# Splitting the maxima and ending both layer norms on GpSimd, with causal masks applied in pairs

**Trace summary.** One profiled execution on the slowest core, in us unless ns is written; L12 is line 12 of the kernel. 1 busy time (PEld: TensorE's weight loads), 2 busy tenths in 40 slices (PEclk: granted clock), 3 DMA queues, 4 the chain that ended last, 5 costly groups with the idle time before them and its releaser, 6 DMA issues.

```text
span 617.2 us, 14706 instructions
## 1 busy us (share of the span) xinstructions
PE 539.1 (87%) x4350; PEld 357.9 (58%) x4350; DVE 490.3 (79%) x1981; ACT 314.3 (51%) x744; POOL 308.8 (50%) x517
## 2 busy tenths in 40 slices
PE   6488798988999999999999999999977997999732
PEld 3122254635566556656656767667757996986421
DVE  3499899887999999899899979878913872769773
ACT  3106665554766666667666656684742452532100
POOL 5404645555354566657873656364782523144431
PEclk9776799878999989999999999999997996999985
DMA  5882231355435455453674465543463698861111
GB/s 166 227 237 74 85 93 36 112 168 167 116 105 153 116 151 155 136 156 102 194 187 129 120 213 161 165 121 106 133 175 112 180 290 277 260 202 28 45 34 36
DMA packets 74670, 88.31 MB, mean 143 GB/s; under 512 B 9824, under 2 KB 56928, under 8 KB 74592
## 3 DMA queue, kind: packets, MB, share of 16 engines
q1 hardware_dynamic: 67408, 77.74, 43.5%
q0 software_dynamic: 3584, 7.35, 3.9%
q10 hardware_dynamic: 3600, 2.30, 1.4%
HBM read 66.11 MB, written 20.84 MB: 141 GB/s over the span
## 4 chain that ended last, share of the span: by engine, by line
PE 52%; DVE 17%; issue 9%; another core or an unknown queue 6%; DMA 5%; ACT 4%; SPq 3%; POOL 1%; ACTq 0%; DVEq 0%
PE ps L1407 13%; PE ps L1269 10%; PE ps L1313 9%; PE ps L1419 7%; DVE sums L1526 4%; PE ps L1324 2%; PE ps L1255 2%; ACT probs L1117 2%; DMA stack<-parts_scratch 2%; DVE acc L1706 2%; PE ps L1429 1%; PE ps L1391 1%; DVE gate L1658 1%; DMA parts_scratch<-parts 1%
## 5 line engine op out<-in xcount | busy, mean ns | idle before, releaser
L1526 DVE CUSTOM_DVE_ANT_0 sums<-ps,mask_sb 128x384 bf16<-128x384 f32 (+3 forms) x512 | 218.1, 483 | 24.2 <-PE ps L1269 20.2
L1117 ACT ACTIVATE probs<-ps 128x512 f32<-128x512 f32 x320 | 170.8, 609 | 52.6 <-PE ps L1269 49.2
L1051 POOL TENSOR_SCALAR_AFFINE_SELECT probs<-probs 128x256 f32<-128x256 f32 (+1 forms) x320 | 114.0, 369 | 126.9 <-ACT probs L1117 120.6
L1269 PE MATMUL ps<-stack 64*128 64x256 bf16 (+3 forms) x1024 | 118.5, 315 | 19.8 <-DMA stack<-parts_scratch 8.5
L1407 PE MATMUL ps<-xgT,w_tile 128*128 128x128 f32 x672 | 94.1, 288 | 2.8 <-issue 1.5
L1407 PEld LDWEIGHTS ps<-xgT,w_tile 128*128 128x128 f32 x672 | 84.9, 200 | 9.7 <-issue 7.9
L1658 DVE SCALAR_TENSOR_TENSOR gate<-th,ps 128x256 f32<-128x256 f32 x116 | 48.3, 416 | 48.7 <-ACT th L1181 45.4
L1269 PEld LDWEIGHTS ps<-stack 64*128 64x128 bf16 x1024 | 42.5, 96 | 76.1 <-issue 17.6
L1073 POOL DMA_INDIRECT yg<-rows_out,slot x56 | 53.8, 962 | 64.3 <-DVE acc L1706 35.4
L1313 PE MATMUL ps<-probs,va 128*32 128x512 f32 (+3 forms) x1024 | 82.4, 465 | 3.2 <-POOL probs L1051 1.8
L1181 ACT ACTIVATE th<-ps 128x256 f32<-128x256 f32 x116 | 45.1, 391 | 57.5 <-PE ps L1407 42.6
(11 more groups left out here) (119 smaller groups left out, 706.9 us busy)
## 6 DMA issues: line engine op xcount, KB each, us to landing
w_tile<-in_experts SPq DMA_DIRECT2D x92, 384.0 KB
stack<-parts_scratch SPq DMA_DIRECT2D x106, 128.0 KB
parts_scratch<-parts SPq DMA_DIRECT2D x16, 384.0 KB
xg<-rows_in SPq DMA_DIRECT2D x18, 256.0 KB
rows_out<-y_routed SPq DMA_DIRECT2D x61, 64.0 KB
rows_in<-zeros SPq DMA_DIRECT2D x14, 192.0 KB, 3.0
x_t<-in_x SPq DMA_DIRECT2D x8, 256.0 KB
x_r<-in_x SPq DMA_DIRECT2D x8, 256.0 KB
```

Of the source, the lines that this page charges most:

```text
L1051: pool.affine_select(out=area, in_=area, compare_op=ALU.is_ge, fill=0.0, base=0, pattern=pattern, channel_multiplier=-1).then_inc(masked, 1)
L1117: act.activation(probs[:, (s * NB + v) % PRING, :], bank("scores", s, v), ACT.Exp, scale=SCALE)\
L1269: return pe.matmul(into[:, at:at + width], here[:, stationary, at_s:at_s + P], here[:, moving, at_m:at_m + width], start=True, stop=True)
L1526: ins = dve.tensor_tensor_reduce(sums[:, use % 2, at:at + w], bank("max", s, u)[:, at:at + w], mask_sb[:, S - w:S], -1.0, 3.0e38, ALU.add, ...
```

**Old kernel.**

| what | value |
|---|---|
| median of three runs | 617.65 us |
| the profiled execution | 618.95 us, span 617.2 us |
| TensorE busy | 539.1 us (87%) |
| VectorE busy | 490.3 us (79%) |
| ScalarE busy | 314.3 us (51%) |
| GpSimd busy | 308.8 us (50%) |
| chain that ended last | TensorE 52%, VectorE 17%, issue 9%, DMA 5% |
| mean granted clock of TensorE | 0.923 |

**Reference program.**

```python
def _layernorm(x, axis=-1, eps=1e-05):
    m = jnp.mean(x, axis=axis, keepdims=True)
    v = jnp.var(x, axis=axis, keepdims=True)
    return (x - m) / jnp.sqrt(v + eps)
...
    q, k = _apply_rope(q), _apply_rope(k)
    scores = jnp.einsum('bhqd,bhkd->bhqk', q, k) / dk ** 0.5
    scores = jnp.where(causal, scores, -jnp.inf)
    attn = jax.nn.softmax(scores, axis=-1)
    out = jnp.einsum('bhqk,bhkd->bhqd', attn, v)
    out = out.swapaxes(1, 2).reshape(B, S, D)
    attention = jnp.einsum('bsi,io->bso', out, Wo)
...
    shared_out = jnp.einsum('tsh,shd->td', jax.nn.silu(sg) * su, sw2)
    logits = xf @ router_w.T + experts_bias
    rw, sel = jax.lax.top_k(logits, K)
    rw = jax.nn.softmax(rw)
    cw = (jax.nn.one_hot(sel, E) * rw[..., None]).sum(axis=1)
    eo = jax.nn.silu(g) * u
    moe_out = jnp.einsum('te,teh,ehd->td', cw, eo, w2)
...
    x = _layernorm(x + attention(x))
    x = _layernorm(x + shared_out + moe_out)
```

**Change tried.** GpSimd instead of VectorE splits the maxima, out of a copy in SBUF that ScalarE makes (mT), since the transposed maxima lie in PSUM. GpSimd, which already computed the reciprocal roots, also does the subtract and multiply of both layer norms. The masks of two banks are made in one call of one or two instructions, and the values wait for pairs. The first norm's sum is written over x_r instead of a tile of its own; the second norm is written over acc, and stored from there. The planner's tables have new values, so the order of work on all engines and the choice of banks differ too.

```diff
-            def mask_unit(s, v):
-                pool.wait_ge(*drained("scores", s, v))
...
-                pool.affine_select(out=area, in_=area, compare_op=ALU.is_ge, fill=0.0, base=0,
-                                   pattern=pattern, channel_multiplier=-1).then_inc(masked, 1)
+            def mask_pair(s, w):
+                for n in range(2):
+                    pool.wait_ge(*drained("scores", s, 2 * w + n))
+                blocks = PAIR_UNITS[w % NU]
+                gap = blocks[-1][2]
+                runs = {0: [(0, S, 2)], S // 2: [(0, S // 2, 4)]}.get(gap, [(0, gap, 2), (S, gap, 2)])
+                for at, step, count in runs:
+                    area = probs[:, (s * NB + 2 * w) % PRING + at // S, 0:P]
+                    area = bass.AP(area.tensor, area.offset, [list(area.ap[0]), [step, count], [1, P]])
+                    ins = pool.affine_select(out=area, in_=area, compare_op=ALU.is_ge, fill=0.0, base=0,
+                                             pattern=[[0, count], [1, P]], channel_multiplier=-1)
+                ins.then_inc(masked, 1)
+
+            def split_max(s, half):
+                k = 2 * s + half
+                pool.wait_ge(*drained("max_rows", s, half))
+                if k > 0:
+                    pool.wait_ge(max_in, 48 * k)
+                pool.tensor_copy(mparts[:, 0, :], mT[:, :]).then_inc(max_chain, 1)
+                pool.wait_ge(max_chain, 3 * k + 1)
+                pool.tensor_tensor(mrest[:, :], mT[:, :], mparts[:, 0, :], ALU.subtract).then_inc(max_chain, 1)
+                pool.wait_ge(max_chain, 3 * k + 2)
+                pool.tensor_copy(mparts[:, 1, :], mrest[:, :]).then_inc(max_chain, 1)
+                pool.wait_ge(max_chain, 3 * k + 3)
+                pool.tensor_tensor(mparts[:, 2, :], mrest[:, :], mparts[:, 1, :], ALU.subtract).then_inc(max_parts, 1)
+
+            def layernorm_end(rows, src, m, ve, rs, rstd_sem, n, dst, dst_sem):
+                pool.tensor_tensor(rs[:, rows], ve[:, rows], minus_half[:, rows], ALU.pow).then_inc(rstd_sem, 1)
+                pool.wait_ge(rstd_sem, n + 1)
+                for t in range(rows.start, rows.stop):
+                    pool.tensor_scalar(dst[:, t, :], src[:, t, :], m[:, t, 0:1], rs[:, t:t + 1],
+                                       ALU.subtract, ALU.mult).then_inc(dst_sem, 1)
...
+            def copy_max_rows(s, half):
+                act.wait_ge(*filled("max_rows", s, half))
+                if s + half > 0:
+                    act.wait_ge(max_parts, 2 * s + half)
+                act.activation(mT[:, :], bank("max_rows", s, half)[0:HH * T, 0:P], ACT.Copy).then_inc(free("max_rows", s, half), 1)
...
-                pe.wait_ge(masked, s * NB + UPG * (g + 1))
+                pe.wait_ge(masked, (s * NB + UPG * (g + 1)) // 2)
...
-                link(dve.tensor_tensor(r1[:, :, :], x_r[:, :, :], bank("out", s, 0).rearrange("p (t d) -> p t d", t=T), ALU.add),
+                link(dve.tensor_tensor(x_r[:, :, :], x_r[:, :, :], bank("out", s, 0).rearrange("p (t d) -> p t d", t=T), ALU.add),
...
             def layernorm2_stats(s, c):
+                if s > 0:
+                    dve.wait_ge(normed, T * s)
```

More of the change, by code:

```diff
@@ L28 @@
 SORTED = [[0], [1, 2], [3, 4], [5, 6]]
[L32 to L43, removed]
@@ L46 @@
-PHASES = 12
[L47 to L109, removed]
[34 rows of a table removed]
-         ("pool", "gather"): (-33.88, -157.77, -227.11, -217.43, -202.59, -215.11, -102.14, -30.3, -171.07, -318.16,
-         -166.09, -212.45),
-         ("pool", "ln1"): (174.59, 26.16, -3.88, -124.34, -93.73, -62.72, 41.82, 65.38, 110.82, 123.7, -99.89, 88.85),
-         ("pool", "ln2"): (96.48, -104.51, -130.46, -88.47, -181.52, 127.14, 209.21, 188.39, 410.85, -0.93, -30.71,
-         -44.16),
-         ("pool", "low"): (265.29, 142.7, 393.68, 365.86, 144.66, 68.78, 163.7, 193.59, 401.09, 547.92, 353.79,
-         298.9),
-         ("pool", "rest"): (471.68, 433.66, 723.24, 633.72, 412.92, 458.27, 564.11, 577.11, 594.71, 594.07, 588.69,
-         638.72),
-         ("pool", "rope"): (-151.6, -49.37, -245.0, -8.51, 244.63, 176.82, -17.11, -137.37, -70.15, 226.07, -101.7,
-         -17.25),
-         ("pool", "scatter"): (-46.82, 99.31, 36.28, 118.16, 61.78, -46.98, 80.69, 264.16, 121.73, 117.7, 88.69,
-         40.84),
-         ("pool", "scores"): (-0.74, -96.81, -205.51, -110.39, -171.56, -203.59, 141.91, 76.77, 67.21, 56.62, -11.24,
-         4.66),
-         ("pool", "shared_rows"): (-125.36, -263.99, -242.97, -161.9, -488.49, -254.25, -163.15, -135.97, -77.73,
-         225.59, 169.35, -12.71),
-         ("sp", "fill"): (128.14, 9.67, 109.17, 50.67, 239.55, 214.96, 206.58, 6.5, -116.13, -41.68, -121.4, 214.29),
-         ("sp", "load_residual"): (151.04, 142.13, 62.11, 6.02, 90.61, 198.92, 416.75, 466.31, 226.24, 129.86, -56.85,
-         -168.9),
-         ("sp", "load_rows"): (-76.59, -118.86, 82.33, -17.74, -245.8, -259.77, -332.25, -65.45, 78.82, -116.87,
-         -269.15, -175.08),
-         ("sp", "load_x"): (-374.25, -222.66, -473.69, -360.64, -250.57, -267.39, -267.66, -292.4, -325.23, -323.99,
-         -338.78, -228.98),
-         ("sp", "maxima"): (15.1, -211.01, -248.14, -98.94, -168.97, -8.13, -56.21, -128.5, -225.52, -136.38, -195.65,
-         -139.84),
-         ("sp", "out_rows"): (-208.46, -135.36, -309.7, -111.13, -230.94, -125.96, -112.11, -12.14, -37.43, 24.51,
-         -3.57, 236.32),
-         ("sp", "stack"): (221.96, 55.46, 114.86, 454.27, 425.89, 209.69, 46.61, 223.13, 203.51, 525.09, 470.39,
-         273.03),
-         ("sp", "store_parts"): (-101.61, -131.66, -90.88, -75.29, -30.85, 73.26, -151.68, -44.65, -3.25, -33.24,
-         319.46, 220.94),
-         ("sp", "store_rows"): (101.98, -6.01, 101.41, 139.7, 247.75, 202.72, 110.75, 147.06, 56.66, 142.88, -21.88,
-         33.4),
-         ("sp", "tables"): (-594.81, -453.33, -314.6, -383.5, -215.88, -326.68, -107.5, -223.81, -352.82, -359.89,
-         -353.98, -391.18),
-         ("sp", "weight"): (-82.3, 157.95, 93.15, 156.47, 9.89, 36.12, 68.36, 234.45, 36.15, 196.93, 69.13, 23.08)}
@@ new lines @@
+AT = dict(weight_ahead=51.3698, tables=-23.8485, fill=-121.0853, fill_step=25.6308, routed0=10.2323, routed1=1.4843,
+          routed2=187.9402, stay=0.0235, values=-4.1326, v=35.7102, rows1=3.644, maxima1=-73.4825, heads_T0=4.0233,
+          heads_T1=-119.5327, out_T=14.4291, out=-62.4089, ln1_stats=14.3197, ln1=-25.1875, x1_T=30.7752,
+          router=51.1332, weights=5.1055, load_residual=51.6443, load_x=-76.435, x_T=-60.8956, project0=-53.2655,
+          project1=-48.4306, rope=-33.1202, rest=49.2254, low=-62.8327, store_parts=-134.5146, stack0=-93.4614,
+          stack1=-93.3392, rows0=-3.9583, maxima0=-74.1193, count=-59.9155, rank=-69.2977, scatter=182.9799,
+          scatter_step=0.9378, shared=24.9249, shared_step=3.147, routed=54.5877, margin=0.8909, apart=0.3935,
+          T=-1.6017, tanh=20.861, glu=-33.9813, down=-17.1301, stored=-39.9851, weight_late=62.1503, gather=-7.6513,
+          gather_step=0.0736, combine=21.1196, lull_from=-58.2295, lull_to=-51.0218, lull=0.2537,
+          routed_last_but_one=-11.6611, routed_last=1.5989, apart_last=0.0333, gather_last=30.2149,
+          gather_step_last=4.9125, combine_last=41.3032, dense=-7.6444, dense_step=3.2632, dense_tanh=25.9897,
+          dense_glu=-26.9549, dense_down=74.0419, dense_mix=47.8787, dense_weight=-97.3775, dense_weight_step=13.8285)
@@ L185 @@
             out_T=(490, 630), out=(970, 1160), x1_T=(490, 660), router=(880, 1060), count=(470, 560), rank=(2450, 2550),
-            T=(110, 290), gate=(910, 1080), down=(460, 620), dense_gate=(1720, 1880), dense_down=(1800, 1960), dense_end=(460, 620), score_pair=(235, 410), max_pair=(235, 410)),
+            T=(110, 290), gate=(910, 1140), down=(460, 690), dense_gate=(1720, 1880), dense_down=(1800, 1960), dense_end=(460, 620), score_pair=(235, 410), max_pair=(235, 410)),
     act=dict(x_T=(490, 620), rope=(960, 1080), rest=(960, 1080), store_last=(600, 3600), stack_first=(635, 3200), v=(490, 620), values=(490, 620), out=(490, 620),
-             x1_T=(490, 620), weights=(110, 220), T=(160, 300), tanh=(275, 410), dense_tanh=(490, 620), down=(173, 300), scores=(480, 620)),
-    dve=dict(project=(1200, 1310), max=(690, 800), max_rows=(1085, 1180), rope=(1160, 1250), rest=(1160, 1250),
-             low=(1160, 1280), heads_T=(803, 910), ln1_stats=(2120, 2260), ln1=(1030, 1140), router=(1955, 2060),
+             x1_T=(490, 620), weights=(110, 220), T=(160, 300), tanh=(275, 410), dense_tanh=(490, 620), down=(173, 300), scores=(480, 680), max_rows=(170, 300)),
+    dve=dict(project=(1200, 1310), max=(690, 800), rope=(1160, 1250), rest=(1160, 1250),
+             low=(1160, 1280), heads_T=(803, 910), ln1_stats=(2120, 2260), router=(1955, 2060),
              weights=(490, 600), count=(560, 660), rank=(1480, 1590), glu=(790, 900), dense_glu=(1280, 1400), mix=(1140, 1260), mix_end=(280, 400), combine=(2340, 2340),
```

(89 more changed lines are left out.)

198 lines of the change are left out of this document (150 added, 48 removed), and 34 rows, old and new, of the table LATER.

**Forecast.** TensorE was taken to bound the middle, VectorE close behind. Regained idle time of 8 to 12 us, less 1 us for pair masks and the end, was put as 617.65 - 10, giving 607.5 us, range 594 to 619.

**After the run.** The edit cost 1.6% of the run time.

The kernel became slower: 626.69 us (median of 10 runs, 623.67 to 629.48) against 617.11 us (10 runs), a ratio of 1.0155 with a 95% interval of 1.0121 to 1.0190, or 9.6 us. The profiled execution after took 625.11 us, with a span of 623.3 us. One more run after, of 633.21 us, counts as slow (over 1.5% above the fastest run of its kernel) and is left out.

A forecast was written before the change was run, and what follows sets the result against it.

The forecast's parts named there:

- the price of a norm on GpSimd: Norms and splits moved to GpSimd: VectorE's 42 us become say 50 us there, at similar or somewhat longer durations.
- what TensorE was waiting for: TensorE's idle time, some 30 us: with VectorE's queue 42 us lighter, a quarter to a third returns, 8 to 12 us.
- The rival: GpSimd's queue: pair masks, splits or norms stuck behind scatters or gathers cost about 16 us, ending at 624; chance 0.13.
- The end: End of the kernel: norms on GpSimd cost about half a microsecond, within the 1 us taken off.
- Pair masks: Masks on GpSimd, made in pairs: fewer and larger instructions save about 18 us of its time in all.
- ScalarE's copies: ScalarE gains sixteen copies of 32 rows for the split maxima, by estimate under 5 us.
- The new order of the work: On all engines: the changed order adds a few microseconds of either sign.

**Why the prediction was wrong.**

The forecast was 607.5 us, 10 us faster, in a range of 594 to 619; the kernel took 626.69 us, 9.6 us slower than the 617.11 us before (ratio 1.0155, 1.0121 to 1.0190).

**The main cause is the two norms' subtract and multiply on GpSimd.** With them alone put back on VectorE, all else as in the changed kernel, it took 621.06 us, ratio 1.0059: 0.96% or 5.9 us of the 9.6 us come back (3 to 9 us by the intervals), though VectorE then has 20.9 us more to do. With them alone moved to GpSimd in the old kernel, in its old order, it took 623.14 us, 1.31% slower (0.68 to 1.95). What costs is their duration: with each norm done twice on GpSimd, one of the two results unused, the kernel took 663.73 us. The causal masks stand behind the norms in GpSimd's queue, and TensorE needs the masks for the products with the values. At one spot TensorE waited 0, 2.04 and 5.13 us for the masks with the norm off GpSimd, there once, and there twice. In total it waited 1.8 us for masks before, 6.9 us after and 20.5 us with the norms doubled. With the norm off GpSimd, TensorE instead waited there for VectorE, in pieces of 0.59, 0.22 and 0.21 us. The wait of 2.04 us cost more than its length, as TensorE's clock fell behind it: the same 32 products took 3.92 us at a granted clock of 0.58, and 2.36 us at 1.00 where the norm was off GpSimd.

**The step that failed first: the price of a norm on GpSimd.** The forecast took all of the moved work at similar or somewhat longer durations, 42 us on VectorE becoming 50, and put what this does to the masks behind it at nothing; it took 1 us off in all, for masks in pairs and for the end. The splits did behave so (22.4 us on GpSimd against 21.3 us). A norm tile took 0.79 to 0.82 us on GpSimd where VectorE took 0.35 to 0.46 us, so the norms were 51.3 us instead of 21.4, and the moved work 73.7 us. One norm tile on VectorE took 2.40 us, which makes half of what lifts the mean there to 0.46 us; by the medians (787 to 791 against 340 to 342 ns) both norms are 2.3 times as long on GpSimd. The Trainium skill, GPSIMD Engine Reference, in its opening calls the Vector engine roughly 2× faster at ordinary elementwise arithmetic. The norms here agree with that (1.8 and 2.3 times by the means), and the small splits of 32 rows do not (1.0 to 1.5 times the usual durations on VectorE). Section 4.1 of the same page of the Trainium skill puts the factor of about 2 at operations with two inputs and has those with one input at roughly line rate. The norm, with one tile and two numbers per row as inputs, does not agree with that at 2.3 times.

**The step that failed second: what TensorE was waiting for.** The forecast held that VectorE's load was behind TensorE's idle time, and that a quarter to a third of some 30 us would come back for 42 us less. (That share is 7.5 to 10 us, and less the 1 us taken off it is 6.5 to 9, where the forecast used 10.) In the trace before, of 78.1 us in which TensorE was idle, waits for VectorE make 20.3 us: 9.3 for the maxima, 6.1 for the experts' hidden values and only 2.2 for the split that was moved. With the splits on GpSimd and the masks in pairs alone, in the old order, VectorE was freed of 17.3 us and the kernel took 615.07 us against 614.98, a ratio of 1.0016 (0.9979 to 1.0053): no gain clear of the noise. In that kernel's trace the waits for VectorE are 12.5 us, 7.8 less, but those for the maxima's parts, which now come by way of ScalarE and GpSimd, rose from 3.6 to 6.9 us, those for masks from 1.8 to 3.7 us, and those for ScalarE from 5.7 to 7.0 us. VectorE's share of busy time, 79% and over 90% in the middle, said how full it was and not how late others were because of it. The kernel takes the maxima three half sequences ahead of the scores that use them, which leaves VectorE room; that this is the reason is my reading, the missing gain is measured.

**The rival came near in its number and had the wrong item at the head of the queue.** The forecast's strongest way to the other side was that pair masks, splits or norms get stuck behind scatters and gathers of about 1 us in GpSimd's in-order queue, sixteen times at the splits, for 16 us and an end at 624 us; slower by over 1% got 13%. The queue was the right place, but what stood at its head were the norms (3.13 us for four tiles, 1.05 us for their root), and the masks were behind them; at the splits, with pair masks, nothing was lost (615.07 us against 614.98). That 624 lies close to 626.69 is luck in part. The loss was held unlikely because GpSimd was only half busy. But its idle time lies where it waits for ScalarE's exponentials (88.6 us ahead of the masks after), and then several masks come due together, seven at the spot above, right ahead of TensorE's need of them.

**The end was undersized.** Half a microsecond was taken off for the norms at the end. From the last variance to the last norm's end the trace shows 3.6 us, against 1.4 us before: 2.2 us. With only the last sequence's norm back on VectorE it was 1.1 us, and the kernel took 624.43 us, a ratio of 1.0143 with an interval too wide (1.0067 to 1.0219) to price it by time.

**What held.** Pair masks saved 19.9 us of GpSimd's time (114.6 to 94.7; forecast 18), and ScalarE's copies took 4.2 us (forecast under 5).

**The new order of the work** was forecast as a few microseconds of either sign. It is worth more, and to the good: with the whole move made in the old order the kernel took 637.59 us, 3.24% slower, against 1.55% with the new order. Part of that may lie in the places of the moved items, which no plan made, and in the buffers, which stayed separate. Each order is fitted to its placement: with norms and splits both put back on VectorE in the new order it took 639.1 us. The planner of the new order counts 2.25 us for a root and four norms (ln1=(2250, 2320) in its table), where the trace shows 1.05 + 3.13 us. Whether a plan with the true duration would hide the norms wasn't tried.

**Open.** After the norms are back, 0.59% (0.22 to 0.97) or 3.6 us is left. It wasn't split further between the new order and the rest. Also open in part is where the 11 us arise that norms and splits cost together on GpSimd in the old order, beyond what each costs alone. The waits of that kernel name both the masks (10.0 us) and the maxima's way into the stack (10.7 us), and TensorE's own instructions take 545.2 us in it, against 540.1 us with the norms alone moved and 537.0 us with the splits alone. How the 5.9 us of the norms divide between waits and the lower clock behind them is known for the one spot alone; over the whole span TensorE was busy 538.1 us with the norms on GpSimd and 538.6 us without.

**What to carry to other kernels.**

Before work is moved off a busy engine, look for who waits for that engine and for which of its results; here the moved splits ended 2.2 us of TensorE's waits, and taking them away gained nothing, as their detour cost waits of its own. A half-idle engine that works in order is no free place: what counts is what stands behind the new work in its queue, and who needs that next. Price the moved instruction by a row of the same operation and shape on the target engine, as the factor differs: here 2.3 for a norm tile by the medians and 1.0 to 1.5 for the steps of a split. A wait of TensorE can cost more than its idle time, so look at the granted clock behind it. To test one part of a change in a kernel whose order is planned, pin the order and move only that part, since each order fits its own placement.

**What the runs showed of the hardware.**

TensorE's granted clock fell behind a wait. Behind 2.04 us of waiting for masks it was 0.58 over the next 3.87 us, and behind 5.13 us, in the kernel that does each norm twice, 0.50 over the next 4.2 us, which is the lower of its two levels (1.2 and 2.4 GHz). With the norms back on VectorE the waits in the 5 us ahead of the same products were of 0.59 us at most, and the clock stayed at 1.00.

A short instruction of VectorE took eight times its usual time while GpSimd worked on two inputs in SBUF. The split's last step took 280 ns in the median on VectorE before, but once 2.33 us. Before, VectorE's and then GpSimd's timeline at that place:

```profile
59.92 0.22 DVE L1539 CAST mparts<-mrest 32x128 bf16<-32x128 f32 x1
60.17 2.33 DVE L1540 TENSOR_TENSOR mparts<-mrest,mparts 32x128 bf16<-32x128 f32 x1
...
59.98 2.37 POOL L885 TENSOR_TENSOR qk<-qk,rest 128x1024 f32<-128x1024 f32 x1
```

VectorE's step began while GpSimd's sum ran and ended 0.15 us after it (62.50 against 62.35). The Trainium skill, SBUF — State Buffer, section Who interferes with whom, says that a VectorE instruction with two SBUF inputs contends with a GpSimd instruction that reads SBUF, and that the pair of ports they share is locked exclusively; this place agrees with it. It happened to few instructions: the means of this step and the one ahead of it are 439 and 337 ns against medians of 280 and 215, which makes 4.5 us of the splits' 21.3 us on VectorE (16 of each). The norm tile of 2.40 us ran beside such a sum too (99.68 to 102.03 us). What this cost the whole kernel was not measured, and the main cause doesn't rest on it.

GpSimd's root of four numbers per row takes 1.05 us, more than its norm of 128 numbers per row (0.79 us); a root of one number per row takes 0.56 us.
